# The inversion of the cross-attention softmax sums moved from VectorE to GpSimd

### What does this kernel compute?

```python
def _L0_xattn_ref(values, keys, query, fm_w, fm_b, fc_w, fc_b):
    ...
    v, k, q = (_feature_map(x, fm_w, fm_b) for x in (v, k, q))
    scores = jnp.einsum('nqhd,nkhd->nhqk', q, k) / jnp.sqrt(jnp.float32(EMBED))
    attn = jax.nn.softmax(scores, axis=-1)
    out = jnp.einsum('nhql,nlhd->nqhd', attn, v)
    out = out.reshape(N, S, HEADS * EXP_DIM)
    return out @ fc_w.T + fc_b
...
x = x + _L0_attn_ref(_layernorm(x, axis=-1), ...)
x = x + _L0_xattn_ref(ctx_1024, ctx_1024, _layernorm(x, axis=-1), ...)
x = x + _L0_ffn_ref(_layernorm(x, axis=-1), ...)
```

### What does the change do?

The 128x8 reciprocal leaves VectorE. The unit of GpSimd that multiplies the weights first raises the same 128x8 sums to the power -1 (`tensor_tensor` with a tile of -1.0) and then multiplies as before. This holds for the tiles of all four batches. VectorE's unit is now the sum alone; its wait for the tile four places back now stands ahead of the sum. The places of all units in the orders stay.

```diff
+LAST = B - 1
+REC_ON_POOL = (0, 1, 2, 3)
+LAST_HALF = (LAST, (1,))
...
+        inverse = sb("inverse", [P, 8])
...
             def xn_(b, t, gg):        # VectorE
                 n = 8 * b + 2 * t + gg
                 wait_exp(dve, n)
+                if b in REC_ON_POOL:
+                    if n >= 4:
+                        dve.wait_ge(xp_ready, n - 3)
+                    dve.tensor_reduce(xsum[:, n % 4, :], x_tile(n).rearrange("p (h l) -> p h l", h=8), AX_X, ALU.add)\
+                       .then_inc(xsum_ready, 1)
+                    return
                 link(dve.tensor_reduce(xsum[:, n % 4, :], x_tile(n).rearrange("p (h l) -> p h l", h=8),
                                        AX_X, ALU.add))
                 if n >= 4:
...
+            pool.memset(inverse[:, :], -1.0).then_inc(pool_chain, 1)
+            pool.wait_ge(pool_chain, 3)
...
             def xn_(b, t, gg):        # GpSimd
                 n = 8 * b + 2 * t + gg
+                if b in REC_ON_POOL:
+                    pool.wait_ge(xsum_ready, sum(i // 8 in REC_ON_POOL for i in range(n + 1)))
+                    pool.tensor_tensor(xrec[:, n % 4, :], xsum[:, n % 4, :], inverse[:, :], ALU.pow).then_inc(xrec_ready, 1)
                 pool.wait_ge(xrec_ready, n + 1)
```

More of the change, by code:

```diff
@@ L30 @@
 X_TILES = 4
-LAST_HALF = (B - 1, (1,))
+LAST = B - 1
+REC_ON_POOL = (0, 1, 2, 3)
+LAST_HALF = (LAST, (1,))
 BANKED = {"frv", "first", "t1", "qk", "v", "op", "t2", "kv", "kf", "z", "xs", "pt", "pv", "fc", "t3", "fr", "fk", "fv"}
@@ L655, in build @@
         xt2_hi_ready, oxt_hi_ready = sem("xt2_hi_ready"), sem("oxt_hi_ready")
-        xmax_ready, xexp_ready, xrec_ready, xp_ready = sem("xmax_ready"), sem("xexp_ready"), sem("xrec_ready"), sem("xp_ready")
+        xmax_ready, xexp_ready, xsum_ready, xrec_ready, xp_ready = sem("xmax_ready"), sem("xexp_ready"), sem("xsum_ready"), sem("xrec_ready"), sem("xp_ready")
         mixr_scaled, mixr_last = sem("mixr_scaled"), sem("mixr_last")
@@ L1741, in _ @@
             pool.memset(xt3[:, :, 0:1], 0.0).then_inc(consts_set, 1)
-            pool.wait_ge(pool_chain, 2)
+            pool.memset(inverse[:, :], -1.0).then_inc(pool_chain, 1)
+            pool.wait_ge(pool_chain, 3)
             def cut(b, which):
```

### What did one profiled run look like?

The page is one execution under the profiler, slowest core; times in us unless marked ns, Lnnn a source line. Parts: engine busy times, 40 slices in busy tenths (PEclk is TensorE's granted clock), DMA queues, the critical chain, the costliest instruction groups (busy, mean ns, idle before and its releaser), DMA issues.

```text
span 437.1 us, 8223 instructions
## 1 busy us (share of the span) xinstructions
PE 423.9 (97%) x2732; PEld 272.7 (62%) x2732; DVE 367.5 (84%) x668; ACT 303.0 (69%) x766; POOL 154.4 (35%) x199
## 2 busy tenths in 40 slices
PE   8999999999999999999999999999999999989897
PEld 6755463566456766566655875566566765467776
DVE  5798777989999887688989898689998989768875
ACT  3868987776796673767788576765788675717642
POOL 2263211118241732208252535107631252453510
PEclk9999999999999999999999999999999999999999
DMA  8679004508200005533203001841101200000001
GB/s 286 226 247 328 18 0 147 191 0 276 85 29 1 1 12 183 190 118 105 71 26 120 2 2 49 288 166 55 46 1 49 73 1 1 1 24 2 1 26 48
DMA packets 22593, 38.23 MB, mean 87 GB/s; under 512 B 2840, under 2 KB 7704, under 8 KB 22296
## 3 DMA queue, kind: packets, MB, share of 16 engines
q1 hardware_dynamic: 22552, 37.71, 25.7%
HBM read 23.02 MB, written 14.68 MB: 86 GB/s over the span
## 4 chain that ended last, share of the span: by engine, by line
PE 75%; DVE 9%; ACT 7%; issue 7%; POOL 1%; DMA 1%; ACTq 0%; DVEq 0%; POOLq 0%
PE av_bank L929 24%; PE s_pair L915 8%; PE m_bank L860 7%; PE m_bank L864 6%; DVE nmax L1460 3%; PE m_bank L1082 3%; ACT e_sb L1222 3%; PE m_bank L1172 3%; PE m_bank L1147 2%; PE m_bank L1094 2%; PE m_bank L989 2%; PE m_bank L1007 2%; PE m_bank L949 2%; PE m_bank L1111 1%; PE m_bank L964 1%
## 5 line engine op out<-in xcount | busy, mean ns | idle before, releaser
L1222 ACT ACTIVATE e_sb<-s_pair,nmax 128x512 f32<-128x512 f32 x256 | 173.9, 690 | 63.8 <-DVE nmax L1460 63.6
L1460 DVE TENSOR_REDUCE nmax<-s_pair 128x2 f32<-128x1024 f32 x128 | 153.2, 1214 | 22.4 <-PE s_pair L915 21.8
L929 PE MATMUL av_bank<-e_sb,v_sb 128*64 128x512 f32 x512 | 119.4, 601 | 1.3 <-DVE ot_lo L1472 0.7
L1765 POOL TENSOR_TENSOR v_sb<-v_sb,rsum 128x256 f32<-128x256 f32 x64 | 40.1, 629 | 153.7 <-DVE rsum L1468 153.6
L929 PEld LDWEIGHTS av_bank<-e_sb,v_sb 128*64 128x64 f32 x512 | 33.1, 136 | 61.3 <-issue 54.9
L915 PE MATMUL s_pair<-q_st,k_st 64*128 64x512 f32 x256 | 53.6, 464 | 1.1 <-ACT e_sb L1222 1.0
L1222 ACT ACTIVATION_READ_ACCUMULATOR e_sb<-s_pair,nmax 128x1 f32 x256 | 52.8, 206 | 0.0
L915 PEld LDWEIGHTS s_pair<-q_st,k_st 64*128 64x128 f32 x256 | 22.0, 184 | 36.9 <-ACT e_sb L1222 19.6
L860 PE MATMUL m_bank<-wo_hi,ot_hi 128*128 128x256 f32 x128 | 36.4, 290 | 0.0
L1774 POOL TENSOR_TENSOR rstd<-veps,power 128x2 f32<-128x2 f32 x24 | 17.1, 712 | 51.9 <-DVE veps L1528 51.9
L864 PE MATMUL m_bank<-wo_lo,ot_hi 128*128 128x256 f32 x128 | 34.9, 278 | 0.0
(11 more groups left out here) (202 smaller groups left out, 812.8 us busy)
## 6 DMA issues: line engine op xcount, KB each, us to landing
q_st<-q_parts SPq DMA_DIRECT2D x31, 256.0 KB, 3.7
k_st<-k_parts SPq DMA_DIRECT2D x31, 256.0 KB, 3.6
k_parts<-qkt_hi SPq DMA_DIRECT2D x7, 512.0 KB, 3.1
k_parts<-qkt_lo SPq DMA_DIRECT2D x7, 512.0 KB, 4.1
q_parts<-qkt_hi SPq DMA_DIRECT2D x8, 256.0 KB, 2.0
q_parts<-qkt_lo SPq DMA_DIRECT2D x8, 256.0 KB, 2.5
out<-x_sb SPq DMA_DIRECT2D x7, 256.0 KB, 2.2
x_sb<-in_x SPq DMA_DIRECT2D x3, 512.0 KB, 5.8
```

What stands on the lines that cost most here:

```text
L929: mm = pe.matmul(av_bank[n % AV_BANKS][64 * par:64 * par + 64, :], v_sb[:, m, 2 * p + par, :], e_sb[:, (4 * q + 2 * i + par) % E_RING, :], ...
L1222: act.activation(e_sb[:, g % E_RING, :], s_pair[k // 2][:, k % 2, :], ACT.Exp, bias=nmax[:, g % 8:g % 8 + 1], accum_out=esum[:, q % 4, k:k ...
L1460: dve.tensor_reduce(nmax[:, at:at + 2], s_pair[i][:, :, :], AX_X, ALU.max, negate=True)\
L1765: pool.tensor_tensor(v_sb[:, m:m + 2, 2 * p:2 * p + 2, :], v_sb[:, m:m + 2, 2 * p:2 * p + 2, :], rsum[:, q % 4, :].rearrange("p (m h) -> p ...
```

### What were the times without the change?

| what | before |
|---|---|
| median time | 438.95 us |
| span of the profiled execution | 437.1 us |
| PE busy | 423.9 us (97%) |
| VectorE (DVE) busy | 367.5 us (84%) |
| ScalarE (ACT) busy | 303.0 us (69%) |
| GpSimd (POOL) busy | 154.4 us (35%) |
| granted TensorE clock | full in all of the 40 slices |
| PE's share of the chain that ended last | 75% |

### What happened to the run time?

Change in run time: +7.0%.

The changed kernel took 470.05 us (median of 6 runs, 467.38 to 474.01) against 439.16 us before in the same comparison: a ratio of 1.0698, 95% interval 1.0675 to 1.0722. It is 31 us slower.

A forecast was written before the change was run, and what follows sets the result against it. TensorE was taken to bound the kernel up to 390 us and a chain of several engines the last batch. The terms 438.95 + 6.5 + 6 - 0.5 gave about 451 us, with a range of 441.3 to 461.

The forecast's parts named there:

- The powers stand ahead of multiplies that TensorE waits for, and VectorE's freed time is worth nearly nothing (0.5 us): All batches: 32 GpSimd powers precede multiplies TensorE's transposes need; VectorE's freed 6.4 us, nearly all off the path, returns 0.5 us.
- One power on 128x8 costs 1.5 us, the middle between a fixed and a growing price: GpSimd, each tile: 1.5 us estimated, between 0.7 us if fixed and 2.2 us if growing by column.
- the dearer form: GpSimd's power growing by column: 0.21 + 8 x 0.25 = 2.2 us each, giving some 460 us for the kernel.
- The last batch loses 6.5 us: Kernel's end: GpSimd's queue ends near 421.7 instead of 414.33, so the norm's power starts 6.5 us later.
- The sum of 2.6 us for each of eight tiles: Last batch, GpSimd from 399.94: 1.55 + 1.04 us for each of eight tiles, plus 1.04 us for the squares between.
- The batches before it lose 6 us: Before the last batch: stalls on transposes or on scaled values, put at some 6 us in all.
- one burst: Three multiplies from 122.97: two powers delay the second by 2.8 us, 2.2 us beyond the slack before its transposes.
- The sum: Whole kernel: 438.95 + 6.5 at the end + 6 for earlier stalls - 0.5 from VectorE, about 451 us.
- the way to no loss at all: GpSimd idle two thirds of the time hides the power, VectorE shortens waits: 437.5 us; faster by over 0.2% had chance 0.06.
- the middle one: The step for the batches before the last: stalls on transposes or scaled values, some 6 us in all.

### Why was the prediction wrong?

The main cause of the 31 us: one power of 128x8 occupies GpSimd for 1.64 us, GpSimd works its units off in order, and the tiles come in groups in most of which the engine, with the power, has little or no free time left. So it falls behind, and TensorE waits for everything that comes out of its queue: 19.9 us, where it had waited 0.6 us. With the power replaced by a product of the same 128x8 operands in the same place (206 ns, the inversion left out) the kernel took 440.16 us, 1.0014 of the time before.

- *The powers stand ahead of multiplies that TensorE waits for, and VectorE's freed time is worth nearly nothing (0.5 us): borne out.* With the product in the power's place, and 32 reciprocals off VectorE, the kernel was 0.7 us slower, not faster. What VectorE's time alone is worth was not measured.
- *One power on 128x8 costs 1.5 us, the middle between a fixed and a growing price: near.* It took 1,637 ns, and the one on 128x2 716 ns. So the price grows with the columns, by 0.15 us for each and not by the 0.25 us of the dearer form.
- *The last batch loses 6.5 us: near.* The trace shows 7.9 us there, and with the power in the last batch alone the kernel took 448.31 us, 8.9 us above the kernel before. The sum of 2.6 us for each of eight tiles was the right way to count. It counted the queue as full, which it was but for one pause of 0.3 us. Power and hand-over took 1.71 us for each tile where 1.55 had been put, which makes 1.3 us for eight (an estimate) and nearly all of the difference to 7.9 us.
- *The batches before it lose 6 us: this step failed.* The traces show 22.4 us, and with the power in the first three batches alone the kernel took 462.55 us, 23.0 us more. The same reckoning had been made for one burst (the second of three multiplies late by 2.8 us, against a slack of 0.6 us) and was then not carried through: the figure of 6 us was set and not worked out. The first three batches have six groups of four tiles, and 2.2 us for each would already have made 13 us (an estimate from the prediction's own terms). Two things were left out of the size. First, the delay grows along a group: from its first multiply or power to its last multiply's end the first group took 11.5 us instead of 6.0, and in the next group GpSimd was on the chain for 15.4 us on end. Second, other units stand behind the tiles. Scaled values had been named, without a size, and squared activations had not: of the 19.9 us that TensorE's matmuls waited for GpSimd in the whole kernel, 3.9 us were for the first and 3.2 us for the second, both unrelated to the softmax.
- *What the queue's occupancy is worth* was shown by itself: with the reciprocal left on VectorE and an idle power of the same size put behind each multiply, the kernel took 465.82 us, 26.4 us more than before. The latency of a tile's own inverse, with all else in which the two kernels differ, is left with some 4 to 5 us of the 31.
- *The granted clock stood in no term.* It fell from 1.00 to 0.978 on average, and TensorE's busy time rose by 10.6 us for the same matmuls. Yet with idle matmuls in six of the waits the clock came back to 0.996 and the time only to 467.98 us: most of the slow matmuls ran while GpSimd was behind anyway. The Trainium skill's page "TensorE: Matmul & The Clock Gate", in its section "HAM oscillation — how this bites in real kernels", describes waits for data that send the array back to half clock. The trace agrees in part: the clock stood at 0.50 behind waits of 0.97 and 1.65 us, but at 1.00 behind one of 2.36 us.
- *The sum* was 6.5 + 6 - 0.5, and measured it was 7.9 + 22.4 in the traces. The low share of busy time on GpSimd (35%) had been named as the way to no loss at all; an average over the span says nothing of groups such as the first, in which the engine had 1.3 us of free time in 6.0 us before the change.

The step to mend is the middle one: with 24 tiles at 1.7 us each (the power's 1.64 us and 0.07 us to the multiply), 41 us are put into the queue, and what is hidden has to be found group by group, from the engine's idle time ahead of each unit. How uneven that is shows with the power taken of two of the eight columns only: at 0.69 us for each power the kernel took 443.72 us, 4.3 us more, and the further 0.94 us of each power cost 26 us.

### What carries over to other kernels?

Before an engine gets more work, add up its queue over each group of dense work, in order, with everything that stands in it, and compare every output's new time with its reader's. Here the power of two columns put 15.6 us more on GpSimd than the product and cost 3.6 us, and the power of eight put 30 us more on it than that of two and cost 26 us: a delay below the slack was all but free, and above it most of it was paid and carried on to the next unit. Don't move a cheap operation (203 ns on VectorE) for the sake of an engine with a lower average load when the other engine's form of it is eight times as long. And when an engine waits and its clock falls, ask who it waits for next before the slow clock is given a price of its own.

### What was not expected of the hardware?

On GpSimd a power is priced by its columns at a rate far from that of a product: 716 ns for 128x2 and 1,637 ns for 128x8 make 154 ns for each column of 128, against 1.6 ns for a product (629 ns for 256 columns, 1,044 ns for 512) and 206 ns for a whole product of 128x8. The Trainium skill's page "GPSIMD Engine Reference", in its section on elementwise cycle accounting, gives about 2.6 cycles an element for the two-input tensor operation, and 4,497 ns as measured for an add of 2,048 columns. The trace agrees for a difference of 128x2048, which took 4,565 ns. These two come to 2.2 ns a column. A column more of a product cost less here (1.6 ns), and a column more of the power in the same instruction some 95 times as much as that.

The granted clock fell behind waits of 0.97 us and 1.65 us with about a microsecond of matmuls between them. It then stood at 0.50 from 128 to 134 us, though TensorE was busy without a gap from 130 us on. Elsewhere in the same trace a single wait of 2.36 us left it at 1.00. And the same pair of waits, 0.68 and then 2.08 us with 0.63 us of transposes between them, came out both ways. In the changed kernel the four transposes behind the second wait, at 269.48 us, took 0.63 us at a clock of 1.00. In the kernel with idle matmuls in six other waits the same transposes, at 264.97 us, took 1.09 us at 0.50. So the lengths of the waits alone did not decide it here, and what did stays open.
